# Row statistics of the second tile in a fused cross-attention and mixture-of-LoRA kernel: bn_stats on VectorE, or a summing addition and centred squares

## Chip, cores and metric

One Trainium2 chip, eight cores, each running the same program on its own 1024 rows. The metric is the device time in microseconds of the slowest core. No core talks to another.

## The reference

```python
x = x + xattn(layernorm(x), ctx, ctx, mask, Wq, Wk, Wv, Wo)   # x: 4 x 2048 x 512 fp32, ctx: 4 x 154 x 512
x = x + ffn(layernorm(x), W1, b1, A1, B1, R1, W2, b2, A2, B2, R2)

def layernorm(x, eps=1e-5):
    m = mean(x); v = var(x); return (x - m) / sqrt(v + eps)    # over the 512 features of a row
def xattn(q_in, k_in, v_in, mask, ...):     # 16 heads of 32, 154 keys
    p = softmax(where(mask == 0, -inf, q k^T / sqrt(32))); return (p v) Wo^T
def ffn(x, ...):                            # hidden size 2048
    return mole(relu(mole(x, W1, b1, A1, B1, R1)), W2, b2, A2, B2, R2)
def mole(x, W, b, A, B, R):                 # 3 experts of rank 8, softmax gates
    return x W + b + (1/8) * sum_e gate_e(x) * (x A_e) B_e
```

## The kernel before

Each core has two tiles of 512 rows (TILES = 2), each tile four blocks of 128 rows (s = 0 to 3). Matrix products are made from fp32 operands cut into a high and a low part (HI, LO), three partial products each: ScalarE copies the high part (`copy`, L1019), VectorE or GpSimd subtracts to get the low part (`less`, L1322). Everything is written by hand for five engines: each engine has one instruction list, in the order in which the calls stand in its block, and semaphores tie them together. An engine runs its list strictly in order, so a call that waits holds up all calls behind it.

Three stages follow one another. First attention for both tiles, in 32 units. Then what is called the passage here: the last product of attention for tile 1 (`stage(("Y", 1, s, ...))`, twelve matmuls for each block), the second layer norm of tile 1, and the first hidden pair (p = 0, 1) of the feed-forward part. Then a loop over the other pairs p of hidden blocks, in which TensorE alternates seven products `p1` to `p7` (six matmuls each, L731) with eight `f2` (twelve matmuls of 270 columns each, L893) for every pair. These seven products are a Strassen-like scheme over four blocks called C11, C21, C12, C22; C12 and C22 belong to tile 1.

In the passage, for each block s of tile 1: VectorE adds the product in PSUM to the row block (`take` for Y, L1424), then `ffn_stats(1, s)` runs `bn_stats` (L1379), `bn_aggr` (L1381) and the addition of eps (L1388); GpSimd raises to the power -1/2 (`power`, L1803); VectorE makes `x_shift` (`shift`, L1400); ScalarE writes the normed block (`norm_x`, L1144); TensorE transposes it (`turn_x`, L688); ScalarE and VectorE take it apart (`take_x`), and VectorE, ScalarE and GpSimd (`x_ops`, L1925, L1927) build from it the operands T1 to T4 and B22 with their high and low parts (`take_op1`, `take_op2`, `take_ops34`). `later_of` and `z1(1)` are products with these operands and wait for all four blocks of T1 (`xop1_lo`). `p1(1)` waits for the four additions `add_y(0, 0, s)` (L1656). `p2` starts when ScalarE has copied the result of `p1` (`keep`). `z1(1)`, `turn_z(2)`, `route(2)` on VectorE with one exponential on ScalarE, `turn_zs(2)` and `copy_zs(2)` are the gates of tile 1; `f1_lora` of C12 and C22 in pair 0 wait for them.

The squares, exponentials, copies and ReLUs all run as ACTIVATE on ScalarE. The statistics of tile 0 and those ahead of attention are `bn_stats` too and are not touched.

The changed kernel calls `tensor_tensor_reduce` for the addition; before has one such call, in `read_scores`:

```python
last = nc.vector.tensor_tensor_reduce(
    out=probs[:, u % DEPTH, h, :], in0=score_bank[h // 2][:, cols], in1=bias[:, t, s, :],
    scale=rstd[:, t, s:s + 1], scalar=NO_KEY, op0=ALU.add, op1=ALU.min,
    accum_out=neg_top[:, u % DEPTH, h:h + 1])
```

Of the kernel before, what the change touches and what calls it, by code (L numbers as in the profile page):

```python
# [225 lines left out]
def build(nc, xT, x, ctx, mask, Wq, Wk, Wv, Wo, Wf, AR12, Bb, out):  # L226
    with ExitStack() as stack:
        def sem(name):
            return stack.enter_context(nc.semaphore(name))
# [9 lines left out]
        x_shift = mem.place("x_shift", [P, SUB], F32)  # L239
        stats = mem.place("stats", [P, 6], F32)  # L240
# [150 lines left out]
        x0_kept, shift_ready, x_step, x_pooled = sem("x0_kept"), sem("shift_ready"), sem("x_step"), sem("x_pooled")  # L391
        xop1_hi, xop1_lo = sem("xop1_hi"), sem("xop1_lo")
# [89 lines left out]
        with nc.Block() as block:  # L482
# [73 lines left out]
            def _(pe):  # L556
# [392 lines left out]
                f2(0, 0, 0)  # L949
                turn_x(1, 2, d_bank)  # L950
                f2(0, 0, 1)
# [16 lines left out]
                f1_lora(1, C22)  # L968
# [48 lines left out]
            def _(act):  # L1017
# [121 lines left out]

                def norm_x(s):  # L1140
# [108 lines left out]
                probs_hi(ALL_UNITS - 1)  # L1249
                keep(1)  # L1250
                gate_exps(1)
# [22 lines left out]
                take_ops34(1)  # L1274
                w2_high(1)
                take_op2(3)
                w1_high(1, ORDER[1])
                relu(1, C11)
                copy_z(2)
                take_ops34(2)  # L1280
                w1_high(1, ORDER[2])
                gate_exps(2)
                w1_high(1, ORDER[3])
                take_ops34(3)
                copy_zs(2)
                copy_minus()
                relu(0, C12)
                relu(0, C22)
                relu(1, C21)
                w1_high(2, ORDER[0])  # L1290
                relu(1, C22)
                w1_high(2, ORDER[1])
                relu(1, C12)
                w1_high(2, ORDER[2])
                w1_high(2, ORDER[3])
                for p in range(1, PAIRS - 1):
# [15 lines left out]
                copy_z(4)  # L1312
                gate_exps(4)
                copy_zs(3)
# [4 lines left out]
            def _(dve):  # L1319
# [76 lines left out]

                def shift(s):

                    dve.wait_ge(rstd_done, ATT_VARS + subs(1, s))
                    nc.vector.tensor_scalar(x_shift[:, s:s + 1], moments[:, TILES + 1, s, 0:1],  # L1400
                                            rstd[:, TILES + 1, s:s + 1], -1.0, ALU.mult, ALU.mult).then_inc(shift_ready, 1)
# [7 lines left out]
                def take(a):  # L1409
# [8 lines left out]
                    if a[0] == "Y":  # L1418
                        _, t, s, _ = a
                        if s == 0:  # L1420
# [3 lines left out]
                        nc.vector.tensor_tensor(xrow[t][:, s, 0:D], bank_of(a[:3])[:, :], xrow[t][:, s, 0:D],  # L1424
                                                ALU.add).then_inc(y1_added, 1)
# [297 lines left out]
                take_op2(2)  # L1723
                result(1, C11)
                take_op2(3)
                take_ops34(0)
                w1_low(1, ORDER[1])
                take_ops34(1)
                route(2)
                w1_low(1, ORDER[2])  # L1730
                take_ops34(2)
                take_ops34(3)
                result(0, C12)
                relu(1, C11)
                w1_low(1, ORDER[3])
                result(0, C22)
                relu(0, C12)
                u2(1)
                w2_low(1)
                relu(0, C22)  # L1740
                u3(1)
                result(1, C21)
                u4(1)
                result(1, C22)
# [258 lines left out]
```

## Time and profile before

| what | us |
|---|---|
| time, median of 3 runs | 358.46 |
| lowest and highest run | 357.94, 374.68 |
| the profiled execution's own time | 358.25 |
| its span, slowest core (core 6) | 356.4 |
| spans of the other cores | 352.5 to 354.5 |
| TensorE busy (matmuls) | 337.5 |
| VectorE busy | 268.2 |
| ScalarE busy | 178.7 |
| GpSimd busy | 126.3 |

The span runs from the first to the last instruction of the core; the execution's own time is 1.85 us longer. Start times in the rows below count from the start of the span of core 6. Busy time of matmuls is modelled at their ends, so a row of several matmuls is longer by a few tenths of a microsecond than the distance to the next row's start.

### The profile page before, as it was taken

To read this page: it belongs to the slowest core of one execution; us is meant where nothing else is said; L and a number is where in the kernel's file an instruction comes from. 1 tells how busy PE (TensorE), PEld (TensorE's weight loads), DVE (VectorE), ACT (ScalarE), POOL (GpSimd) and SP (SyncE) were. 2 spreads that over 40 slices of the span, in tenths; PEclk is the share of its full clock that TensorE was granted. 3 is DMA by queue.
4 is the path that set the end of the run, shared out by engine and by line. 5 is a ranking of instruction groups with operands and counts; after the bars stand their busy time and mean duration, and the time that the engine had idled before them with its cause. 6 is when DMAs were issued, how large, how long until landed. Compare 5 with 4: busy or idle time off the path is not lost.

```text
span 356.4 us, 5970 instructions; the slowest of 8 cores (352.5 to 356.4 us)
## 1 busy us (share of the span) xinstructions
PE 337.5 (95%) x1931; PEld 293.0 (82%) x1931; DVE 268.2 (75%) x713; ACT 178.7 (50%) x501; POOL 126.3 (35%) x160
## 2 busy tenths in 40 slices
PE   7679998999999999999889999999999999999996
PEld 7567886778888777888558899899898999999874
DVE  3789699998979995489579769296593874946746
ACT  1768899999978898226443142032330323212120
POOL 9147958777665665146500400300302003000000
PEclk9889999999999999999999999999999999999999
DMA  7961808300003011106000100303003011020006
GB/s 149 305 238 38 196 6 241 115 2 0 1 3 123 1 53 66 59 1 185 2 0 11 51 0 0 123 0 111 13 2 121 2 60 62 2 66 0 0 2 235
DMA packets 14703, 23.56 MB, mean 66 GB/s; under 512 B 3568, under 2 KB 5872, under 8 KB 14192
## 3 DMA queue, kind: packets, MB, share of 16 engines
q1 hardware_dynamic: 14672, 23.17, 21.9%
q8 instruction: 16, 0.26, 0.3%
q14 instruction: 15, 0.12, 0.1%
HBM read 20.28 MB, written 2.10 MB: 63 GB/s over the span
## 4 chain that ended last, share of the span: by engine, by line
PE 72%; DVE 10%; ACT 6%; DMA 5%; issue 3%; POOL 2%; SPq 1%; DVEq 0%; POOLq 0%; ACTq 0%
PE banks L893 22%; PE banks L731 22%; PE banks L660 15%; PE banks L888 3%; DMA b_raw<-Bb 3%; DVE probs L1478 3%; ACT probs L1123 2%; PE banks L573 2%; PE banks L753 2%; DMA ctx_raw<-ctx 2%; PE banks L583 2%; PE banks L703 1%; DVE xrow L1656 1%; DVE pT L1322 1%; SPq L506 1%
## 5 line engine op out<-in xcount | busy, mean ns | idle before, releaser
L893 PEld LDWEIGHTS banks<-w2s,hid 128*128 128x128 f32 x576 | 76.3, 189 | 2.6
L893 PE MATMUL banks<-w2s,hid 128*128 128x270 f32 x576 | 77.5, 289 | 0.0
L1918 POOL TENSOR_TENSOR w_raw<-w_raw 128x256 f32<-128x256 f32 x28 | 22.0, 786 | 119.3 <-DMA w_raw<-Wf 117.6
L1656 DVE TENSOR_TENSOR xrow<-banks,xrow 128x540 f32<-128x540 f32 (+1 forms) x64 | 45.0, 710 | 19.0 <-PE banks L893 18.5
L1216 ACT ACTIVATE hid<-hid_raw 128x512 fp32r<-128x512 f32 x32 | 20.1, 632 | 75.8 <-DVE hid_raw L1538 75.8
L1123 ACT ACTIVATE probs<-probs,neg_top 128x154 f32<-128x154 f32 x128 | 52.6, 419 | 3.0 <-DVE neg_top L1478 2.9
L731 PE MATMUL banks<-xops,w1s 128*128 128x512 f32 x210 | 52.6, 392 | 0.0
L731 PEld LDWEIGHTS banks<-xops,w1s 128*128 128x128 f32 x210 | 38.7, 188 | 7.2
L1478 DVE CUSTOM_DVE_ANT_0 probs<-banks,bias,rstd 128x154 f32<-128x154 f32 x128 | 40.6, 373 | 3.5 <-PE banks L573 2.1
L1538 DVE TENSOR_TENSOR hid_raw<-banks,sum 128x512 f32<-128x512 f32 x32 | 21.8, 684 | 27.3 <-PE banks L753 27.1
L1872 POOL TENSOR_TENSOR normed<-probs,inv_total 128x512 f32<-128x512 f32 x32 | 33.5, 1046 | 22.8 <-DVE inv_total L1487 22.5
L573 PE MATMUL banks<-keys,qT 128*128 128x308 f32 x128 | 27.3, 322 | 5.3 <-DVE qT L1322 2.6
L573 PEld LDWEIGHTS banks<-keys,qT 128*128 128x128 f32 x128 | 20.3, 188 | 12.1 <-DVE neg_top L1478 6.4
L1019 ACT ACTIVATE sum<-banks 128x512 f32<-128x512 f32 x9 | 5.4, 597 | 43.1 <-PE banks L731 43.1
L660 PE MATMUL banks<-xnT,wq 128*128 128x512 f32 x96 | 25.1, 405 | 0.0
L1123 ACT ACTIVATION_READ_ACCUMULATOR probs<-probs,neg_top 128x1 f32 x128 | 25.1, 196 | 0.0
L660 PE MATMUL banks<-pT,vals 128*128 128x512 f32 x96 | 24.5, 399 | 0.5 <-DVE pT L1322 0.5
L1322 DVE TENSOR_TENSOR pT<-banks,pT 128x512 fp32r<-128x512 f32 x32 | 21.9, 683 | 3.2 <-ACT pT L1019 2.9
L1592 DVE SCALAR_TENSOR_TENSOR hid<-hid_raw,hid 128x512 fp32r<-128x512 f32 x32 | 21.9, 700 | 2.3 <-ACT hid L1216 1.4
L660 PE MATMUL banks<-wo,oT 128*128 128x512 f32 x96 | 23.3, 395 | 0.0
L731 PE MATMUL banks<-xnT,w1s 128*128 128x512 f32 x84 | 21.9, 396 | 0.5 <-DVE xrow L1656 0.5
L660 PEld LDWEIGHTS banks<-pT,vals 128*128 128x128 f32 x96 | 17.4, 188 | 4.3 <-DVE pT L1322 0.9
(150 smaller groups left out, 611.9 us busy)
## 6 DMA issues: line engine op xcount, KB each, us to landing
w_raw<-Wf SPq DMA_DIRECT2D x16, 512.0 KB, 4.2
out<-xrow SPq DMA_DIRECT2D x8, 256.0 KB, 2.2
wq_raw<-Wq SPq DMA_DIRECT2D x4, 256.0 KB, 11.4
wk_raw<-Wk SPq DMA_DIRECT2D x4, 256.0 KB, 10.7
xT_raw<-xT SPq DMA_DIRECT2D x4, 256.0 KB, 8.4
xrow<-x SPq DMA_DIRECT2D x4, 256.0 KB, 11.4
wv_raw<-Wv SPq DMA_DIRECT2D x1, 1024.0 KB, 15.1
xT_raw<-xT SPq DMA_DIRECT2D x1, 1024.0 KB, 7.3
```

What stands on the lines that cost most here:

```text
L573: last = pe.matmul(score_bank[p][:, 0:PAIR], qT[:, g % 2, p, s * P:(s + 1) * P], keys[:, g, p, j, :], start=(j == HI), stop=(j == LO))
L660: last = pe.matmul(place[:, 0:cols], *pairs[n], start=(n == 0), stop=(n == len(pairs) - 1))
L731: last = pe.matmul(place[:, :], weights(i, c), moving(k, c), start=(start and n == 0), stop=(read and n == 5))
L893: done = pe.matmul(y_place(p, t, s)[:, half, 0:DZ // 2], rows, w2(p, i, b)[:, cols], start=(i == 0 and m == 0), stop=(i == 1 and m == 2))
L1123: last = nc.scalar.activation(own, own, ACT.Exp, bias=neg_top[:, u % DEPTH, h:h + 1], scale=-1.0, accum_out=total[:, u % DEPTH, h:h + 1])
L1322: return nc.vector.tensor_tensor(place, whole, raw(high), ALU.subtract)
L1478: last = nc.vector.tensor_tensor_reduce(out=probs[:, u % DEPTH, h, :], in0=score_bank[h // 2][:, cols], in1=bias[:, t, s, :], scale=rstd[: ...
L1538: nc.vector.tensor_tensor(place[:, :], psum[:, :], other[:, :], ALU.add).then_inc(done, 1)
L1592: nc.vector.scalar_tensor_tensor(out=hid(p, block)[:, LO, :], in0=whole(p, block), scalar=0.0, in1=raw(hid(p, block)[:, HI, :]), op0=ALU.m ...
L1656: nc.vector.tensor_tensor(rows, psum, rows, ALU.add).then_inc(y2_added, 1)
L1872: nc.gpsimd.tensor_tensor(own[:, 0:HG * P].rearrange("p (h k) -> p h k", h=HG), probs[:, u % DEPTH, :, 0:P], inv.to_broadcast([P, HG, P]), ...
L1918: nc.gpsimd.tensor_tensor(own[:, to, :], own[:, one, :], own[:, two_, :], op).then_inc(w1_sums, 1)
```

## The change

In the second tile the addition on VectorE becomes a `tensor_tensor_reduce` that also gives the sum of each row. VectorE makes the negative mean from it, ScalarE computes the squares of (x - mean) with their sum (its full output goes to `x1_normed`, which `norm_x` overwrites later), and VectorE makes var + eps. `bn_stats` and `bn_aggr` are gone for this tile. In addition the calls of the passage stand in a new order on TensorE, ScalarE, VectorE and GpSimd, the loop over pairs has a new order on TensorE and VectorE, and two calls at the end change places. No DMA is added or moved. The diff, without the three new [128, 4] tiles and the two new semaphores:

```diff
@@ TensorE
                 stage(TAIL[6])
                 turn_x(1, 1, e_bank)
                 f2(0, 0, 0)
+                f2(0, 0, 1)
                 turn_x(1, 2, d_bank)
-                f2(0, 0, 1)
                 f2(0, 0, 2)
                 f2(0, 0, 3)
                 turn_x(1, 3, e_bank)
                 p1(1)
-                later_of(0)
                 p2(1)
                 z1(1)
+                later_of(0)
                 turn_z(2)
                 later_of(1)
                 turn_zs(2)
+                f1_lora(0, C22)
                 f1_lora(0, C12)
                 p6(1)
-                f1_lora(0, C22)
                 p7(1)
                 p5(1)
+                f1_lora(1, C22)
                 p4(1)
-                f1_lora(1, C22)
                 f2(0, 1, 0)
...
                 for p in range(1, PAIRS - 1):
+                    p1(p + 1)
                     p5(p + 1)
+                    f2(p, 0, 0)
+                    p2(p + 1)
+                    f2(p, 0, 1)
+                    p7(p + 1)
                     p6(p + 1)
-                    f2(p, 0, 0)
-                    p1(p + 1)
-                    f2(p, 0, 1)
-                    p2(p + 1)
-                    p7(p + 1)
+                    f1_lora(p + 1, C22)
                     f2(p, 0, 2)
-                    f1_lora(p + 1, C22)
                     p4(p + 1)
                     f2(p, 0, 3)
                     f2(p, 1, 0)
...
                 f2(p, 1, 0, True)
-                f2(p, 1, 1, True)
                 lora2(0, 0)
                 lora2(0, 1)
                 lora2(0, 2)
+                f2(p, 1, 1, True)
@@ ScalarE
+                def x_squares(s):
+                    act.wait_ge(mean_ready, s + 1)
+                    act.wait_ge(p_full, ALL_UNITS)
+                    nc.scalar.activation(x1_normed[:, s, :], xrow1[:, s, 0:D], ACT.Square,
+                                         bias=minus_mean[:, s:s + 1], scale=1.0,
+                                         accum_out=square_sum[:, s:s + 1]).then_inc(squares_summed, 1)
...
                 relu(0, C21)
+                x_squares(0)
+                x_squares(1)
                 norm_x(0)
+                x_squares(2)
                 take_x(0, d_bank)
+                w1_high(1, ORDER[0])
                 norm_x(1)
                 take_x(1, e_bank)
+                x_squares(3)
                 norm_x(2)
+                take_x(2, d_bank)
+                take_op2(0)
+                take_op2(1)
                 take_op1(0)
-                take_op2(0)
-                take_x(2, d_bank)
-                w1_high(1, ORDER[0])
-                take_op2(1)
+                take_op2(2)
+                norm_x(3)
                 take_op1(1)
-                norm_x(3)
+                take_x(3, e_bank)
                 take_ops34(0)
-                take_op2(2)
                 take_op1(2)
-                take_x(3, e_bank)
+                take_ops34(1)
                 keep(2)
+                take_op2(3)
                 take_op1(3)
...
@@ VectorE
+                def x_mean(s):
+                    dve.wait_ge(y1_added, subs(1, s))
+                    nc.vector.tensor_scalar(minus_mean[:, s:s + 1], row_sum[:, s:s + 1], -1.0 / D, None,
+                                            ALU.mult).then_inc(mean_ready, 1)
+                def x_variance(s):
+                    dve.wait_ge(squares_summed, s + 1)
+                    nc.vector.tensor_scalar(var_eps[:, TILES + 1, s:s + 1], square_sum[:, s:s + 1], 1.0 / D, EPS,
+                                            ALU.mult, ALU.add).then_inc(var_done, 1)
...
-                        nc.vector.tensor_tensor(xrow[t][:, s, 0:D], bank_of(a[:3])[:, :], xrow[t][:, s, 0:D],
-                                                ALU.add).then_inc(y1_added, 1)
+                        nc.vector.tensor_tensor_reduce(
+                            out=xrow1[:, s, 0:D], in0=bank_of(a[:3])[:, :], in1=xrow1[:, s, 0:D], scale=1.0,
+                            scalar=0.0, op0=ALU.add, op1=ALU.add, accum_out=row_sum[:, s:s + 1]).then_inc(y1_added, 1)
...
                 take(TAIL[2])
-                result(0, C21)
                 result(0, C11)
                 relu(0, C11)
+                result(0, C21)
                 take(TAIL[3])
-                ffn_stats(1, 0)
                 relu(0, C21)
+                x_mean(0)
+                take(TAIL[4])
+                x_mean(1)
+                x_variance(0)
                 shift(0)
-                take(TAIL[4])
-                ffn_stats(1, 1)
                 take(TAIL[5])
+                x_mean(2)
+                x_variance(1)
                 shift(1)
-                ffn_stats(1, 2)
+                x_variance(2)
                 take_x(0, d_bank)
+                take(TAIL[6])
+                x_mean(3)
                 shift(2)
-                take(TAIL[6])
-                ffn_stats(1, 3)
+                add_y(0, 0, 0)
+                x_variance(3)
                 take_x(1, e_bank)
-                add_y(0, 0, 0)
                 shift(3)
-                take_op1(0)
                 add_y(0, 0, 1)
                 take_x(2, d_bank)
+                take_op1(0)
                 add_y(0, 0, 2)
                 w1_low(1, ORDER[0])
                 add_y(0, 0, 3)
                 take_op2(0)
                 take_op1(1)
                 take_op2(1)
+                take_op2(2)
                 take_x(3, e_bank)
                 take_op1(2)
                 take_op1(3)
...
                 take_ops34(3)
+                take_op2(3)
+                relu(1, C11)
                 result(0, C12)
-                relu(1, C11)
+                relu(0, C12)
+                result(0, C22)
+                u2(1)
                 w1_low(1, ORDER[3])
...
                 for p in range(1, PAIRS - 1):
                     add_y(p, 0, 0)
                     result(p + 1, C11)
-                    add_y(p, 0, 1)
                     relu(p + 1, C11)
                     u2(p + 1)
+                    add_y(p, 0, 1)
                     u3(p + 1)
+                    add_y(p, 0, 2)
                     u4(p + 1)
                     result(p + 1, C22)
-                    add_y(p, 0, 2)
...
                     result(p + 1, C21)
+                    relu(p + 1, C21)
                     add_y(p, 1, 1)
-                    relu(p + 1, C21)
                     result(p + 1, C12)
@@ GpSimd
                 power(TILES + 1, 0, ATT_VARS + subs(1, 0))
                 power(TILES + 1, 1, ATT_VARS + subs(1, 1))
+                x_ops(0)
                 power(TILES + 1, 2, ATT_VARS + subs(1, 2))
                 power(TILES + 1, 3, ATT_VARS + subs(1, 3))
-                x_ops(0)
                 x_ops(1)
```

## Rows read from the trace of the kernel before

**Rows 1.** The page, busy time of each engine with its share of the span.

```profile
PE 337.5 (95%) x1931; PEld 293.0 (82%) x1931; DVE 268.2 (75%) x713; ACT 178.7 (50%) x501; POOL 126.3 (35%) x160
```

**Rows 2.** Busy time by stretch: start:end, length, then each engine, clock, DMA.

```profile
143.00:168.00 25.00, 24.66 (x140) 21.35 (x138) 19.00 (x47) 9.93 (x21) 10.70 (x14) 1.00 0.28 86
168.00:191.00 23.00, 19.79 (x87) 14.60 (x88) 16.75 (x39) 9.07 (x19) 4.89 (x7) 1.00 0.01 3
...
214.00:237.00 23.00, 23.00 (x147) 21.07 (x146) 15.73 (x25) 6.09 (x11) 2.96 (x4) 1.00 0.15 48
...
329.00:356.00 27.00, 24.02 (x135) 20.00 (x133) 17.58 (x42) 3.84 (x8) 0.00 (x0) 1.00 0.21 78
```

**Rows 3.** TensorE in order of time: start, length, what, [idle before, releaser].

```profile
157.30 2.99 PE L660 MATMUL banks<-wo,oT 128*128 128x512 f32 x12
160.13 0.60 PE L688 MATMUL banks<-ident,x_normed 128*128 128x128 f32 x4
...
167.07 0.60 PE L688 MATMUL banks<-ident,x_normed 128*128 128x128 f32 x4
168.16 1.67 PE L731 MATMUL banks<-xnT,w1s 128*128 128x512 f32 x6 [0.50 <-DVE xrow L1656]
171.46 3.03 PE L731 MATMUL banks<-xops,w 128*128 128x512 f32 x12 [1.63 <-DVE xops L1322]
...
179.56 0.46 PE L711 MATMUL banks<-ident,z_rows 66*128 66x66 f32 x4 [0.68 <-ACT z_rows L1019]
182.92 0.64 PE L718 MATMUL banks<-ident,zs 128*96 128x128 f32 x4
184.24 0.50 PE L753 MATMUL banks<-zsT,b1s 96*128 96x512 f32 x1 [0.68 <-ACT zsT L1019]
...
190.77 1.67 PE L893 MATMUL banks<-w,hid 128*128 128x270 f32 x12
```

**Rows 4.** Groups by line and shape: count, busy us, mean ns, idle before.

```profile
L1478 DVE CUSTOM_DVE_ANT_0 probs<-banks,bias,rstd 128x154 f32<-128x154 f32 x128 | 40.6, 373 | 3.5 <-PE banks L573 2.1 <-POOL rstd L1803 0.9 <-ACT probs L1123 0.5
...
L1123 ACT ACTIVATION_READ_ACCUMULATOR probs<-probs,neg_top 128x1 f32 x128 | 25.1, 196 | 0.0
...
L1379 DVE BATCH_NORM_STATS2 stats<-xrow 128x6 f32<-128x512 f32 x12 | 8.3, 689 | 2.2 <-POOL xrow L1856 2.0
...
L1144 ACT ACTIVATE x_normed<-xrow,x_shift,rstd 128x512 f32<-128x512 f32 x4 | 3.2, 810 | 3.9 <-DVE x_shift L1400 3.8
...
L1381 DVE BATCH_NORM_AGGREGATE moments<-stats 128x2 f32<-128x6 f32 x16 | 2.9, 182 | 0.6
...
L1424 DVE TENSOR_TENSOR xrow<-banks,xrow 128x512 f32<-128x512 f32 x4 | 2.8, 689 | 0.6 <-PE banks L660 0.6
...
L1511 DVE TENSOR_TENSOR xops_raw<-banks,xops_raw 128x256 f32<-128x256 f32 x4 | 1.6, 410 | 0.0
...
L1019 ACT ACT_TABLE_LOAD x1 | 1.3, 1283 | 0.7 <-PEq L1996 0.7
...
L1388 DVE TENSOR_SCALAR var_eps<-moments 128x1 f32<-128x1 f32 x8 | 1.2, 154 | 0.3
```

**Rows 5.** VectorE in order of time, same columns as Rows 3.

```profile
151.70 0.69 DVE L1424 TENSOR_TENSOR xrow<-banks,xrow 128x512 f32<-128x512 f32 x1
...
168.03 1.08 DVE L1322 TENSOR_TENSOR xops<-xops_raw,xops 128x256 fp32r<-128x256 f32 x3
...
170.80 1.39 DVE L1322 TENSOR_TENSOR xops<-xops_raw,xops 128x256 fp32r<-128x256 f32 x2 [0.36 <-ACT xops L1019]
```

**Rows 6.** ScalarE in order of time.

```profile
155.10 0.82 ACT L1144 ACTIVATE x_normed<-xrow,x_shift,rstd 128x512 f32<-128x512 f32 x1 [3.83 <-DVE x_shift L1400]
...
169.87 0.60 ACT L1019 ACTIVATE sum<-banks 128x512 f32<-128x512 f32 x1 [1.78 <-PE banks L731]
```

**Rows 7.** GpSimd in order of time.

```profile
156.87 0.55 POOL L1803 TENSOR_TENSOR rstd<-var_eps,minus_half 128x1 f32<-128x1 f32 x1 [2.06 <-DVE var_eps L1388]
...
162.75 0.75 POOL L1925 TENSOR_TENSOR xops_raw<-xops_raw,x_turned 128x256 f32<-128x256 f32 x1
```

More of the change, by code:

```diff
@@ L239, in build @@
         x_shift = mem.place("x_shift", [P, SUB], F32)
+        row_sum = mem.place("row_sum", [P, SUB], F32)
+        minus_mean = mem.place("minus_mean", [P, SUB], F32)
+        square_sum = mem.place("square_sum", [P, SUB], F32)
         stats = mem.place("stats", [P, 6], F32)
@@ L391, in build @@
         x0_kept, shift_ready, x_step, x_pooled = sem("x0_kept"), sem("shift_ready"), sem("x_step"), sem("x_pooled")
+        mean_ready, squares_summed = sem("mean_ready"), sem("squares_summed")
         xop1_hi, xop1_lo = sem("xop1_hi"), sem("xop1_lo")
@@ L1249, in _ @@
                 probs_hi(ALL_UNITS - 1)
+                gate_exps(1)
                 keep(1)
-                gate_exps(1)
                 copy_zs(1)
@@ L1255, in _ @@
                 relu(0, C21)
+                x_squares(0)
+                x_squares(1)
                 norm_x(0)
+                x_squares(2)
                 take_x(0, d_bank)
+                w1_high(1, ORDER[0])
                 norm_x(1)
                 take_x(1, e_bank)
+                x_squares(3)
                 norm_x(2)
+                take_x(2, d_bank)
+                take_op2(0)
+                take_op2(1)
                 take_op1(0)
-                take_op2(0)
-                take_x(2, d_bank)
-                w1_high(1, ORDER[0])
-                take_op2(1)
+                take_op2(2)
+                norm_x(3)
                 take_op1(1)
-                norm_x(3)
+                take_x(3, e_bank)
                 take_ops34(0)
-                take_op2(2)
                 take_op1(2)
-                take_x(3, e_bank)
+                take_ops34(1)
                 keep(2)
+                take_op2(3)
                 take_op1(3)
-                take_ops34(1)
+                take_ops34(2)
                 w2_high(1)
-                take_op2(3)
+                relu(1, C11)
                 w1_high(1, ORDER[1])
-                relu(1, C11)
                 copy_z(2)
-                take_ops34(2)
                 w1_high(1, ORDER[2])
                 gate_exps(2)
-                w1_high(1, ORDER[3])
                 take_ops34(3)
                 copy_zs(2)
+                relu(0, C12)
+                w1_high(1, ORDER[3])
                 copy_minus()
-                relu(0, C12)
                 relu(0, C22)
-                relu(1, C21)
                 w1_high(2, ORDER[0])
                 relu(1, C22)
+                relu(1, C21)
                 w1_high(2, ORDER[1])
-                relu(1, C12)
                 w1_high(2, ORDER[2])
                 w1_high(2, ORDER[3])
+                relu(1, C12)
                 for p in range(1, PAIRS - 1):
@@ L1312, in _ @@
                 copy_z(4)
+                copy_zs(3)
                 gate_exps(4)
-                copy_zs(3)
                 copy_zs(4)
@@ L1722, in _ @@
                 take_op1(3)
-                take_op2(2)
                 result(1, C11)
-                take_op2(3)
                 take_ops34(0)
@@ L1728, in _ @@
                 take_ops34(1)
+                w1_low(1, ORDER[2])
                 route(2)
-                w1_low(1, ORDER[2])
                 take_ops34(2)
                 take_ops34(3)
+                take_op2(3)
+                relu(1, C11)
                 result(0, C12)
-                relu(1, C11)
+                relu(0, C12)
+                result(0, C22)
+                u2(1)
                 w1_low(1, ORDER[3])
-                result(0, C22)
-                relu(0, C12)
-                u2(1)
+                u3(1)
+                relu(0, C22)
+                result(1, C22)
                 w2_low(1)
-                relu(0, C22)
-                u3(1)
+                add_y(0, 1, 0)
                 result(1, C21)
                 u4(1)
-                result(1, C22)
-                relu(1, C22)
-                add_y(0, 1, 0)
                 w1_low(2, ORDER[0])
@@ L1750, in _ @@
                 add_y(0, 1, 1)
+                relu(1, C22)
+                relu(1, C12)
                 w1_low(2, ORDER[1])
                 add_y(0, 1, 2)
-                add_y(0, 1, 3)
-                relu(1, C12)
                 w1_low(2, ORDER[2])
                 w1_low(2, ORDER[3])
+                add_y(0, 1, 3)
                 for p in range(1, PAIRS - 1):
@@ L1779, in _ @@
                         w1_low(p + 2, ORDER[2])
+                    relu(p + 1, C22)
+                    relu(p + 1, C12)
                     add_y(p, 1, 2)
-                    relu(p + 1, C12)
-                    relu(p + 1, C22)
                     if p + 2 < PAIRS:
```

5 lines of the change are left out of this document (3 added, 2 removed).

## The prediction

> **What bounds the kernel now.** I read the page first: TensorE is busy 95% of the span, VectorE 75%, ScalarE 50% [rows 1]. Then busy time by stretch, because an average over the stages says nothing about one of them [rows 2]. In a stretch of the loop over pairs TensorE is busy for 23.00 of 23.00 us, at the full granted clock. From 143 to 168 us, where the statistics of tile 1 lie, it is busy for 24.66 of 25. Only from 168 to 191 us does it stand still: 19.79 of 23. In the last stretch the 3 us without TensorE are the last addition and the output. So a change of order or of VectorE's load can only give back what is idle between 167 and 191 us; the loop has nothing to give. The third view, TensorE in order of time, names these places [rows 3]: 0.50 us ahead of p1(1) at 168.16 (it waits for add_y(0, 0, 3)), 1.63 ahead of later_of(0) at 171.46 (the low part of T1 of the last block), 0.68 ahead of turn_z(2) at 179.56 (copy of z by ScalarE), 0.68 ahead of the lora product at 184.24 (copy of zs). Together 3.49 us, or 1% of the time. That is the ceiling of the gain; 2% would be 7.2 us.
>
> Where do the statistics stand in this? While they run TensorE always has work in its queue: turn_x(1, 3) starts at 167.07 without a wait, behind the fourth f2. The bn_stats chain of before is off the path, except that it fills VectorE's list, and VectorE's list is late afterwards: from 168.03 three differences of operands run in front of take_x(3), and the last low part of T1 starts at 170.80 after a wait for ScalarE, whose copy for p1 (keep, 0.60 us at 169.87) stands ahead of the copy of T1 [rows 5, 6]. So the wait of 1.63 us is one of order, not of bn_stats.
>
> **The statistics, part by part.** Removed from VectorE, four times: bn_stats 0.689, bn_aggr 0.182, eps 0.154 = 1.03 us, 4.1 in all [rows 4]. Added, four times: x_mean and x_variance, each a one-column operation, 0.154 by the row of eps: 0.31 us. The summing addition replaces an addition of 0.689. The trace has this instruction only at 154 columns and with another second operation: 0.373 us. A plain addition of two such operands costs 0.410 at 256 columns and 0.689 at 512, 1.09 ns for a column, so 0.299 at 154; the summing form costs 0.074 more there, and 0.76 at 512 if that is a fixed price. Bounds: 0.69 (sum for free) and 1.24 (the whole 0.373 grows with the columns). I take 0.76, because the fixed price is what separates the nearest two forms. VectorE gets 4 x (1.03 - 0.31 - 0.07) = 2.6 us lighter, at 1.24 us only 0.7.
>
> ScalarE gets four squares of 512 columns. The nearest row is norm_x, 0.810 with two per-row operands, and an accumulator read is 0.196 [rows 4]: 0.9 for a square with overlap, bounds 0.7 and 1.0, 3.6 us in all. ScalarE is busy 9.9 of 25 us between 143 and 168 [rows 2], and idle for 3.83 us before norm_x(0) [rows 6], so its load is covered; what counts is the length of the chain for one block. Before: addition at 151.70, norm_x(0) at 155.10, normed at 155.92 [rows 5, 6], with turn_x(1, 0) some 1 us later, behind the third Y product (it ends at the start of the row at 157.30). After, for block 0: addition to 152.46, relu(0, C21) to 153.1, mean 153.25, square to 154.1; x_variance(0) stands behind the second addition, which can't start before 154.4, and behind x_mean(1): 155.45; GpSimd 0.55 [rows 7]: 156.05; shift 156.25; norm_x, behind x_squares(1): 157.1. TensorE arrives at 156.95 to 157.1. The cover is used up: 0 to 0.15 us of wait. For block 1: third addition to 157.9, x_mean(2), x_variance(1) 158.15, rstd 158.75; on ScalarE x_squares(2), take_x(0) and w1_high(1, 0) (moved ahead, 0.5 us) are before norm_x(1), which so ends at 160.5; TensorE comes out of the fourth Y product at about 160.4 (160.13 in the modelled row, and late by what block 0 cost) and waits 0.15 to 0.4. In block 2, x_ops(0) on GpSimd (two operations of 0.75) is moved ahead of power(2); the rstd comes 1.5 us later, about 162.3, and shift(2) holds VectorE until then, with add_y(0, 0, 0), x_variance(3), take_x(1) and shift(3) queued behind. But f2(0, 0, 0) only ends at 162.5, and turn_x(1, 2) now stands behind f2(0, 0, 1): covered. In block 3 norm_x(3) is moved behind take_op2(2), which waits for VectorE's take_x(2): it ends near 167.4, and the fourth f2 near 167.45. Covered by less than 0.1. I take 0.3 us for all four, bounds 0 and 1.2 (the summing addition at 1.24 and the squares at 1.0 lengthen each link by 0.6 at most, and only blocks 0 and 1 pass that on). The 0.50 ahead of p1 stays: the fourth addition begins when the fourth f2 ends, whatever VectorE had done before.
>
> **The order on TensorE behind p1(1).** p2 is moved to directly behind p1. It needs keep: the copy starts 1.71 us after p1 did and takes 0.60 [rows 3, 6]; a product's six matmuls are issued in 1.4, so TensorE waits for one copy, which in the rows at 179.56 and 184.24 is 0.68 of idle time. I take 0.68. The order of before hid it behind the wait for T1. z1(1) comes next, at about 172.4. The low part of T1 of block 3: VectorE goes through four differences of 0.33 (168.03 row: three in 1.08) from 168.4, take_x(3) until 170.75, ScalarE's take_op1(3) until about 171.4, the difference until 171.8. So the 1.63 goes, with 0.5 us of slack, at the price of the 0.68. turn_z(2) stood directly behind z1(1); now later_of(0), 2.8 us, is between, and the copy of z (0.6) is hidden: 0.68 goes. turn_zs(2) still stands behind turn_z(2) and later_of(1), 3.36 us later as before. The copy of zs ahead of the lora products is exposed as before, 0.68. Behind it stand f1_lora(0, C22), f1_lora(0, C12), p6, p7, p5: VectorE after the gates has two ops34 of 0.61, op2(3) 0.33, relu(1, C11) 0.61, result(0, C12) 0.61, then relu(0, C12), which waits for ScalarE's ReLU (0.7), and result(0, C22): 4.7 us after turn_zs started, and p5 comes 4.6 to 4.7 after it. p7 and p6 are covered, p5 waits 0 to 0.2; I take 0.15. What stands behind relu(0, C12) on VectorE's list, u2, has 1.2 us until p4. Sum of this stretch: before 1.63 + 0.68 + 0.68 = 2.99; after 0.68 + 0.68 + 0.15 = 1.51. Saved 1.48.
>
> **The loop.** For each pair: products 1.4 us, f2 1.5 [rows 3]. With p1 first, p2 comes 2.9 us after p1 is issued, behind p5 and f2(p, 0, 0); keep needs 0.9 of it. u2 now waits for p6 at about 10.2 us of the pair; p4 needs it at 12.0, slack 0.9. add_y(p, 0, 1) stands behind u2 and is needed at 13.6: slack 1.9. relu(C21) ahead of add_y(p, 1, 1) waits for ScalarE and leaves f2(p, 1, 3) 0.7 of slack. VectorE is busy 15.7 of 23 us, ScalarE 6.1 [rows 2], so nothing piles up. 0 us, bounds 0 and 0.1 per pair. The end: lora2(0, 0) to (0, 2) need copy_zs(3), which is moved ahead of gate_exps(4), and TensorE has the same work and no idle time there: 0.
>
> **Sum.** 358.25 + 0.3 - 1.48 = 357.07; the median of the runs is 0.2 above the profiled execution, which is less than I can resolve. I predict 357.0.
>
> **A rule that speaks against it.** The trace shows one table load on ScalarE, 1.28 us, at the start, and exponentials, copies and ReLUs run behind it without another [rows 4]. Square hasn't run. If it isn't in the loaded table, a load stands ahead of x_squares(0), in ScalarE's idle 3.83 us, and one ahead of the exponential of route(2), which is on the chain of the gates: it costs 0 if the engine can load while it waits, else 1.28. That gives 357.0 + 1.3 = 358.3. The Trainium skill, "ScalarE: Activation LUTs", section "Table sets: the hidden batching unit", says that functions are loaded in named sets, with cheap ones in every set as filler, and asks to batch by set. By its section "What ACT_TABLE_LOAD costs" a switch is about 2.66 us with its drain, which would make this case about 359.7, an estimate from that page. No row of before shows Square with either outcome.
>
> **Rivals.** (a) No change, 358.2 (357.8 to 358.8): the idle time only moves, by the table load above or because z1(1) waits for T1 after all: if the chain take_x(3), take_op1(3) runs 0.5 us later than I put it, each further 0.1 us costs 0.1. For it: VectorE has one more difference ahead of take_x(3) than before. Against it: p2 lies in between. (b) Slower, 359.7 (358.7 to 361): the chain addition, mean, square, variance, rstd, shift, norm over four engines becomes the bound at turn_x(1, s). Place: the four turns between 157 and 167 us; price: what x_normed(s) is later than TensorE. I reckon 0.3 in sum; from 1.8 us in sum the gain is used up, and 0.8 a turn makes 3.2, so 358.25 - 1.48 + 3.2 = 360; where two turns are late it is 358.4. For it: three covers of under 0.15 us, GpSimd's x_ops(0) before power(2), in-order queues with three engines waiting for each other. Against it: TensorE's f2 of 1.5 us are between the turns. (c) More is gained, 355.5 (354.8 to 356.1): no turn waits, VectorE's 2.6 us reach add_y(0, 0, 3) so that 0.50 goes too, and the copy for p2 is shorter than I think. Against it: that addition waits for f2. (d) The loop waits once in each of six pairs, from 0.9 us of slack upwards: 0.3 each gives 358.8, 1 us each 363.
>
> **How the numbers follow.** Chances: forecast (356.3 to 357.8) 0.57; (a) 0.17; (b) 0.10; (c) 0.12; (d) 0.04. The range of 8 in 10 holds the forecast, (a), most of (c) and the near end of (b): 355.3 to 359.2. 2% is 7.2 us, about what a measurement of this kernel can tell from no change. Faster than that would need more than all idle time between 143 and 356 us: 0.01. Slower needs the far ends of (b) or (d): 0.03. Within: 0.96.
>
> **What would show it.** Right: between turn_zs and p1 TensorE idle in two pieces near 0.68, none of 1.63; turns late by tenths; the summing addition near 0.76 us; squares near 0.8 with a read behind; no second table load; f2(0, 1, 0) near 189.5 instead of 190.77; loop stretches at 23.00 of 23.00. Wrong: idle time ahead of the transposes of x_normed, ahead of z1(1), a table load before the second tile's exponential, or idle time in each pair.

## Result and the profile after

| | before | after |
|---|---|---|
| median, us (20 runs each) | 358.36 | 357.34 |
| ratio of after to before, 95% interval | | 0.9976 [0.9967, 0.9985] |
| profiled execution's span, slowest core, us | 356.4 | 355.5 |

The change makes the kernel 0.24% faster, some 0.9 us; forecast were 357.0 us and "within 2%". A few runs in which a whole die had a lower clock are left out of the ratios.

Busy time by stretch of the changed kernel answers to [rows 2]:

```profile
143.00:168.00 25.00, 24.95 (x141) 21.31 (x139) 15.82 (x48) 12.56 (x27) 10.33 (x14) 1.00 0.29 85
168.00:191.00 23.00, 21.16 (x98) 15.70 (x97) 18.60 (x39) 11.47 (x23) 5.74 (x7) 1.00 0.01 4
...
214.00:237.00 23.00, 23.00 (x145) 20.99 (x145) 15.88 (x26) 6.20 (x11) 3.27 (x4) 1.00 0.15 48
```

From 143 to 168 us VectorE (third engine column) is 3.2 us lighter and ScalarE 2.6 heavier. Part of that is only moved into the next stretch, where VectorE is 1.9 heavier; its total on the page falls by 2.0 us, from 268.2 to 266.2. TensorE's busy time in the second stretch rises from 19.79 to 21.16 us. TensorE in order of time, after, answers to [rows 3]:

```profile
157.26 0.66 PE L692 MATMUL banks<-ident,x_normed 128*128 128x128 f32 x4
157.68 2.98 PE L664 MATMUL banks<-wo,oT 128*128 128x512 f32 x12
160.54 0.66 PE L692 MATMUL banks<-ident,x_normed 128*128 128x128 f32 x4
...
167.53 0.60 PE L692 MATMUL banks<-ident,x_normed 128*128 128x128 f32 x4
168.51 1.66 PE L735 MATMUL banks<-xnT,w1s 128*128 128x512 f32 x6 [0.38 <-DVE xrow L1686]
170.85 1.67 PE L735 MATMUL banks<-xnT,w1s 128*128 128x512 f32 x6 [0.69 <-ACT sum L1023]
...
173.53 2.02 PE L707 MATMUL banks<-xops,ar 128*66 128x512 f32 x8
175.38 2.94 PE L735 MATMUL banks<-xops,w 128*128 128x512 f32 x12
178.16 0.41 PE L715 MATMUL banks<-ident,z_rows 66*128 66x66 f32 x4
178.38 3.03 PE L735 MATMUL banks<-xops,w 128*128 128x512 f32 x12
181.46 0.64 PE L722 MATMUL banks<-ident,zs 128*96 128x128 f32 x4
182.78 0.73 PE L757 MATMUL banks<-zsT,b1s 96*128 96x512 f32 x2 [0.68 <-ACT zsT L1023]
183.36 4.61 PE L735 MATMUL banks<-xops,w1s 128*128 128x512 f32 x18
...
189.68 1.68 PE L897 MATMUL banks<-w,hid 128*128 128x270 f32 x12
```

The 1.63 us ahead of later_of(0) and the 0.68 ahead of turn_z(2) are gone, the 0.69 for keep is new, and the 0.68 for zs has stayed. The wait ahead of p1 is 0.38 instead of 0.50. The 18 matmuls p6, p7, p5 take 4.61 us; where p5 does not wait they take 4.27 (below), so 0.34 of hidden wait is in that row.

Attention ends at another moment in each execution: the first Y product starts between 146.9 and 150.1 us in the kernels below. I therefore count from that start (148.76 before, 148.89 after) to a few marks, the last of which is the last addition on VectorE (at 353.06 and 352.31):

| mark, us from the start of Y(1, 0) | before | after | step |
|---|---|---|---|
| turn_x(1, 0) | 8.18 | 8.37 | +0.19 |
| turn_x(1, 1) | 11.37 | 11.65 | +0.28 |
| turn_x(1, 3) | 18.31 | 18.64 | +0.33 |
| p1(1) | 19.40 | 19.62 | +0.22 |
| first lora product of pair 0 | 35.48 | 33.89 | -1.59 |
| f2(0, 1, 0) | 42.01 | 40.79 | -1.22 |
| last addition | 204.30 | 203.42 | -0.88 |

The -0.88 at the end agrees with the ratio. It doesn't depend on the core: the last mark lies between 204.20 and 204.30 on the eight cores before, and between 203.33 and 203.42 after. So 1.81 us are gained between p1 and the lora products; 0.22 are lost ahead of p1, 0.37 up to f2(0, 1, 0), and 0.34 net in the loop and behind.

The new operations, grouped by line and shape (mean ns behind the comma), answer to [rows 4]:

```profile
L1148 ACT ACTIVATE x_normed<-xrow,minus_mean 128x512 f32<-128x512 f32 x4 | 2.9, 725 | 2.6 <-DVE minus_mean L1416 2.6
...
L1453 DVE CUSTOM_DVE_ANT_0 xrow<-banks,xrow 128x512 f32<-128x512 f32 x4 | 2.7, 674 | 2.0 <-PE banks L664 2.0
...
L1023 ACT ACT_TABLE_LOAD x1 | 1.3, 1283 | 0.7 <-PEq L2030 0.7
...
L1148 ACT ACTIVATION_READ_ACCUMULATOR x_normed<-xrow,minus_mean 128x1 f32 x4 | 0.7, 186 | 0.0
...
L1416 DVE TENSOR_SCALAR minus_mean<-row_sum 128x1 f32<-128x1 f32 x4 | 0.6, 151 | 0.1
...
L1453 DVE DVE_READ_ACCUMULATOR2_ANT row_sum<- 128x1 f32 x4 | 0.3, 81 | 0.0
```

The summing addition is 0.674 and its read 0.081, 0.75 together, against 0.76 forecast. But the two overlap, as VectorE in order of time shows:

```profile
160.69 0.69 DVE L1453 CUSTOM_DVE_ANT_0 xrow<-banks,xrow 128x512 f32<-128x512 f32 x1 [0.31 <-PE banks L664]
161.31 0.08 DVE L1453 DVE_READ_ACCUMULATOR2_ANT row_sum<- 128x1 f32 x1
161.43 0.15 DVE L1416 TENSOR_SCALAR minus_mean<-row_sum 128x1 f32<-128x1 f32 x1
```

x_mean, which needs the sum, starts 0.74 us after the addition did; before, bn_stats started 0.72 after the plain addition (151.70 and 152.42). So the sum costs the chain next to nothing. The square is 0.725 with a read of 0.186; from its start to the end of the read it is 0.82 (153.83 to 154.65), against 0.9 forecast. There is one table load, as before.

### The profile page after: what moved, and what is told of

Its sections match the earlier page's. It is cut to its first block, busy times and chain, and to the rows that moved or that the text cites. A ratio compares the mean times of both kernels' runs of the same rounds, so it can differ in the third digit from the quotient of the medians.

```text
span 355.5 us, 5982 instructions; the slowest of 8 cores (352.4 to 355.5 us)
## 1 busy us (share of the span) xinstructions
PE 338.2 (95%) x1931; PEld 292.8 (82%) x1931; DVE 266.2 (75%) x713; ACT 183.2 (52%) x509; POOL 128.4 (36%) x160
## 4 chain that ended last, share of the span: by engine, by line
PE 74%; DVE 11%; DMA 4%; ACT 4%; POOL 3%; issue 2%; SPq 2%; DVEq 0%; POOLq 0%; ACTq 0%
PE banks L897 23%; PE banks L735 22%; PE banks L664 15%; DVE probs L1508 4%; DMA wk_raw<-Wk 4%; PE banks L892 3%; PE banks L577 2%; PE banks L757 2%; PE banks L587 2%; DVE pT L1338 2%; ACT probs L1127 1%; PE banks L707 1%; SPq L494 1%; DVE xrow L1686 1%; POOL wk L1845 1%
## 5 line engine op out<-in xcount | busy, mean ns | idle before, releaser
L1952 POOL TENSOR_TENSOR w_raw<-w_raw 128x256 f32<-128x256 f32 x28 | 24.2, 865 | 116.0 <-DMA w_raw<-Wf 114.3
L1622 DVE SCALAR_TENSOR_TENSOR hid<-hid_raw,hid 128x512 fp32r<-128x512 f32 x32 | 23.4, 745 | 9.9 <-ACT hid L1228 9.8
L1568 DVE TENSOR_TENSOR sum<-banks,sum 128x512 f32<-128x512 f32 x21 | 14.3, 683 | 12.2 <-PE banks L735 12.2
```

Source lines behind the costliest of these rows:

```text
L1568: nc.vector.tensor_tensor(place[:, :], psum[:, :], other[:, :], ALU.add).then_inc(done, 1)
L1622: nc.vector.scalar_tensor_tensor(out=hid(p, block)[:, LO, :], in0=whole(p, block), scalar=0.0, in1=raw(hid(p, block)[:, HI, :]), op0=ALU.m ...
L1952: nc.gpsimd.tensor_tensor(own[:, to, :], own[:, one, :], own[:, two_, :], op).then_inc(w1_sums, 1)
```

## The experiments

All are compared with the kernel before, on the chip they ran on. "Marks" are distances from the start of Y(1, 0), as above: to f2(0, 1, 0) and to the last addition. Each experiment has 5 to 12 runs.

| kernel | ratio [95%] | marks |
|---|---|---|
| before | 1 | 42.01, 204.30 |
| the change | 0.9976 [0.9967, 0.9985] | 40.79, 203.42 |
| e1 statistics alone | 1.0021 [1.0010, 1.0033] | 42.49, 204.72 |
| e2 orders alone | 0.9984 [0.9969, 1.0000] | 40.77, 203.40 |
| e3 change, old loop | 0.9972 [0.9958, 0.9986] | 40.76, 202.99 |
| e4 two moved calls | 0.9967 [0.9954, 0.9980] | 40.16, 202.41 |
| e5 e4, p6 first | 0.9963 [0.9949, 0.9977] | 40.26, 202.83 |
| e6 squares twice | 0.9996 [0.9981, 1.0011] | 41.50, 204.13 |
| e7 repaired | 0.9961 [0.9946, 0.9977] | 40.24, 202.97 |
| e8 e7, p6 first | 0.9972 [0.9959, 0.9985] | 40.38, 203.13 |
| e9 e7 and w1_low early | 0.9947 [0.9933, 0.9961] | 40.25, 202.32 |
| e10 e4 again | 0.9954 [0.9938, 0.9971] | 40.23, 202.45 |
| e11 the change again | 0.9979 [0.9966, 0.9991] | 40.75, 203.39 |

e1 to e4 ran in one job, e5 to e8 in one, e9 to e11 in one. Repeats of one kernel (e4 and e10, the change and e11) differ by 0.04 in the last mark; their ratios differ between jobs by up to 0.0013.

**e1, statistics alone.** ffn_stats replaced in the old orders; ScalarE's squares go ahead of or behind the norms as they fit. VectorE's list, cut short and put on one line:

```diff
-ffn_stats(1, 0); relu(0, C21); shift(0); take(TAIL[4]); ffn_stats(1, 1); take(TAIL[5]); shift(1)
+x_mean(0); relu(0, C21); x_variance(0); shift(0); take(TAIL[4]); x_mean(1); x_variance(1); take(TAIL[5]); shift(1)
```

> The kernel before with only the new statistics (summing addition, x_mean, x_squares, x_variance, the new shift) put where ffn_stats and norm_x stand; every other call keeps its old place. Theory (the gain is one of TensorE's order, the statistics were hidden): the three waits of 1.63, 0.68 and 0.68 us behind p1(1) stay, the turns are 0 to 0.6 us late because each block passes through four engines; 358.3 to 359.0 us, no gain. Rival (VectorE's lighter load is what gains): about 357.3 us, and the wait ahead of later_of(0) falls by 1 us or more.

Measured: slower, by 0.21%. The three waits behind p1(1) are as before (1.6, 0.7, 0.7), and the one ahead of p1 is doubled (0.97 us for 0.50). TensorE's waits in this kernel (us in total, times, longest), then VectorE in order of time:

```profile
PE banks L735 <- DVE xops L1338: 1.6, 1, 1.6
PE banks L735 <- DVE xrow L1686: 1.0, 1, 1.0
PE banks L715 <- ACT z_rows L1023: 0.7, 1, 0.7
PE banks L757 <- ACT zsT L1023: 0.7, 1, 0.7
```

```profile
155.31 0.15 DVE L1422 TENSOR_SCALAR var_eps<-square_sum 128x1 f32<-128x1 f32 x1 [0.88 <-ACT x_normed L1148]
...
159.06 0.22 DVE L1429 TENSOR_SCALAR x_shift<-minus_mean,rstd 128x1 f32<-128x1 f32 x1 [0.66 <-POOL rstd L1837]
...
162.44 0.21 DVE L1429 TENSOR_SCALAR x_shift<-minus_mean,rstd 128x1 f32<-128x1 f32 x1 [0.66 <-POOL rstd L1837]
...
165.58 1.10 DVE L1338 TENSOR_TENSOR w1s<-w_raw,w1s 128x512 fp32r<-128x512 f32 x1
```

VectorE has less to compute and stands still instead: 0.5 to 1.1 us for each answer of ScalarE or GpSimd. It comes to the third addition of add_y 0.22 us later than before (17.49 against 17.27 from the start of Y). Between the third and the fourth stands w1_low(1, ORDER[0]), which here takes 1.10 us beside GpSimd's operations, and 0.82 before (row 166.65 below). Together p1 is 0.49 later, on each of the eight cores. The theory was right that nothing is gained. It expected the loss at the turns; these are on time (8.17 and 11.38), and the loss lay at p1.

**e2, orders alone.** bn_stats back on VectorE where x_mean stands, no squares, all new orders.

> The changed kernel with bn_stats, bn_aggr and eps back on VectorE for tile 1 and no squares; all orders are the new ones. Theory: the turns are on time again (0.3 to 0.4 us back), VectorE's 2.6 us more are hidden behind TensorE's work, the waits behind p1(1) are as in the changed kernel; 356.8 to 357.4 us, as fast as the changed kernel or 0.1% faster. Rival (the new orders need the lighter VectorE): 358 us or more, with a wait ahead of z1(1) or of p5(1).

Marks 40.77 and 203.40, level with the change's 40.79 and 203.42; its ratio, 0.9984, is not apart from the change's. The statistics are worth 0.0 to 0.1 us in the new orders: 0.02 by these marks, 0.10 by the medians of the eight cores (203.49 and 203.39). But turn_x(1, 0) is late here too, at 8.50 with 0.17 us of wait, against 8.37 in the change and 8.18 before. So the theory's second half falls: the lateness of the turns comes from the orders (the new places of calls ahead of norm_x), not from the chain over four engines. e1 shows the same from the other side: the chain in the old orders, and turns on time.

**e3, old loop.** The change with the loop of before on TensorE and VectorE.

> The changed kernel with the loop over pairs in the order of before, on TensorE and VectorE. In the trace a pair took 22.96 us before and 23.00 after, and the first last-pair f2 waits about 0.27 us after the change for an addition. Theory (the new loop order costs some tenths at the end and in the pairs): 356.8 to 357.1 us, the first f2 of the last pair without a wait. Rival (these tenths are noise of single executions): 357.3 us, no difference.

The last mark falls by 0.43 us; the ratio, 0.9972, can't tell that from the change. The chain of waits shows the first f2 of the last pair at 1.39 us as before, where the change has:

```profile
332.70 3.05 PE banks L897 x24
335.75 0.01 issue
335.76 1.66 PE banks L892 x6
```

The 0.27 are explained by VectorE in order of time in the changed kernel: two relu calls (0.69 each, the second waiting for ScalarE) now stand ahead of add_y(6, 1, 2), which so starts at 335.00, at least 0.7 us after its f2, and the next f2 needs it at 335.76.

```profile
333.60 1.47 DVE L1622 SCALAR_TENSOR_TENSOR hid<-hid_raw,hid 128x512 fp32r<-128x512 f32 x2
335.00 1.51 DVE L1686 TENSOR_TENSOR xrow<-banks,xrow 128x540 f32<-128x540 f32 x2
```

The six pairs took 137.73 us before and 138.00 after; no row shows idle time in them. From the first f2 of one pair to that of the next it is 22.95, 22.97, 22.93, 22.98, 22.93 us before and 22.94, 23.05, 22.94, 23.05, 22.94 after: every second pair is 0.07 to 0.08 longer. It is so on all eight cores of the change, e2 and e11, and on none of before, e3 and e4, so it comes with the new order of the loop. What in that order costs it is open. The busy time of a stretch (23.00 of 23.00 in both kernels) doesn't show it.

**e4 and e10, two moved calls.** The kernel before with this alone:

```diff
                 p1(1)
-                later_of(0)
                 p2(1)
                 z1(1)
+                later_of(0)
                 turn_z(2)
```

> The kernel before with one thing changed: on TensorE p2(1), z1(1) stand directly behind p1(1) and later_of(0) behind them. No other engine's order, no statistics changed. Theory: the wait of 1.63 us gives way to one of about 0.68 for keep, the 0.68 ahead of turn_z(2) goes, so 1.3 to 1.6 us less idle time and 356.9 to 357.2 us: the whole gain of the change from two moved calls. Rival (the orders of ScalarE and VectorE must go with it): the copy of z or the sum of C11 is late on ScalarE and VectorE, and the time is 357.8 to 358.4 us.

> The kernel before with the two moved calls, again, on the same chip as the changed kernel. Theory: ratio to before 0.994 to 0.9965, and lower than the changed kernel's in the same job by 0.002 to 0.004. Rival: level with the changed kernel.

TensorE's waits in e4 between 140 and 356 us:

```profile
PE banks L731 <- ACT sum L1019: 0.7, 1, 0.7
PE banks L753 <- ACT zsT L1019: 0.7, 1, 0.7
PE banks L731 <- DVE xrow L1656: 0.5, 1, 0.5
```

The same waits go and the same one comes as in the change, and nothing is lost elsewhere: -1.89 and -1.85 us to the last addition, ratios 0.9967 and 0.9954. The theory had 1.3 to 1.6 less idle time, which is a little short. With e11 in the same job as e10:

> The changed kernel again, on the same chip. Theory: ratio to before 0.997 to 0.9985, higher than the two moved calls.

0.9954 [0.9938, 0.9971] against 0.9979 [0.9966, 0.9991]: two moved calls give twice what the whole change gives. The intervals touch slightly; the marks, 202.45 against 203.39, are clearly apart.

**e6, squares twice.**

> The changed kernel with each square made twice on ScalarE, the second waiting for the first (about 0.75 us more in each of the four chains); the outputs are the same. Theory (in the new orders the chain of blocks 0 and 1 has no cover left at turn_x(1, 0) and turn_x(1, 1)): these turns are later by 0.5 to 0.9 us each in the sum of 0.8 to 1.3, and the time is above the changed kernel by that, ratio to before 1.000 to 1.001. Rival (ScalarE's idle time of 3.8 us covers it): no change, ratio 0.997 to 0.998.

turn_x(1, 0) waits 0.57 us and comes at 8.89 instead of 8.37; turn_x(1, 1) at 12.40 instead of 11.65; the last mark is 0.71 later, the ratio 0.9996.

```profile
158.03 0.66 PE L693 MATMUL banks<-ident,x_normed 128*128 128x128 f32 x4 [0.57 <-ACT x_normed L1160]
158.44 3.00 PE L665 MATMUL banks<-wo,oT 128*128 128x512 f32 x12
161.54 0.66 PE L693 MATMUL banks<-ident,x_normed 128*128 128x128 f32 x4
```

So the cover of the chain was indeed used up: of 0.75 us more in each link, 0.7 reach the end, about once for all four blocks and not once for each; that is a little less than the 0.8 to 1.3 expected. ScalarE's idle time did not cover it.

**e5, e7, e8, e9.** e5 puts p6(1) ahead of the lora products to cover the copy of zs. e7 is e3 with x_variance(0) ahead of take(TAIL[4]), norm_x(0) ahead of x_squares(1), w1_high(1, ORDER[0]) behind norm_x(1), and result(0, C22) ahead of relu(0, C12). e8 adds e5's step to e7, with take_op2(3) ahead of the gates on VectorE. e9 is e7 with

```diff
 add_y(0, 1, 1)
+w1_low(2, ORDER[1])
 relu(1, C22)
 relu(1, C12)
-w1_low(2, ORDER[1])
```

> The kernel before with the two moved calls (p2(1) and z1(1) directly behind p1(1)) and, on TensorE, p6(1) ahead of f1_lora(0, C12) instead of behind it; bn_stats and all other orders as before. Theory (every exposed wait for ScalarE's copy can be covered by a ready product): the 0.68 us ahead of the first lora product goes, so 0.5 to 0.7 us below the kernel with two moved calls, ratio to before 0.994 to 0.996. Rival (the covered time comes back as a wait of p7, p5 or p4 for the sums behind C12): ratio 0.996 to 0.998, with a new wait of 0.5 us or more ahead of p7, p5 or p4.

> The changed kernel with the loop order of before and three repairs: x_variance(0) ahead of take(TAIL[4]) on VectorE with norm_x(0) ahead of x_squares(1) on ScalarE; w1_high(1, ORDER[0]) behind norm_x(1); result(0, C22) ahead of relu(0, C12) on VectorE. Theory (what the change lost against the two moved calls are four small waits, named by these places): the first two turns come 0.3 to 0.4 us earlier, p5(1) 0.3 earlier, no wait at the last pair; ratio to before 0.995 to 0.9965, level with the kernel with two moved calls. Rival (the statistics themselves cost the difference): ratio 0.997 to 0.998.

> As the repaired kernel, with p6(1) ahead of both lora products on TensorE and take_op2(3) moved ahead of the gates on VectorE, so that its operand is ready. Theory: 0.5 to 0.7 us below the repaired kernel, ratio to before 0.993 to 0.995, level with the kernel before with the same three moved calls, since bn_stats is hidden there. Rival (the new statistics free VectorE for something that then counts): 0.5 us or more below that kernel.

> The repaired kernel (new statistics, loop of before, the first two turns and p5 repaired) with w1_low(2, ORDER[1]) on VectorE ahead of relu(1, C22) and relu(1, C12), as before the change; in the repaired kernel the first p5 of the loop waited 0.47 us for it. Counted from the start of the first product of Y to the last addition on VectorE, before took 204.30 us, the change 203.42, two moved calls 202.41, the repaired kernel 202.97. Theory (the statistics are worth nothing where the order is right, and cost nothing): 202.4 to 202.6, level with the two moved calls. Rival (bn_stats off VectorE still gains something): 202.0 or less.

e5: the wait came back one product later, as its rival said (e8: 0.78 there):

```profile
183.33 0.63 PE L753 MATMUL banks<-zsT,b1s 96*128 96x512 f32 x2
184.51 4.56 PE L731 MATMUL banks<-xops,w1s 128*128 128x512 f32 x18 [0.55 <-DVE hid_raw L1538]
```

p7 needs the sum of C12, which VectorE can only make after the lora product. p6 can fill one of the two holes, and before it filled the second. In e5 a further 0.21 us of wait for an addition stands ahead of f2(0, 1, 3), so it ends 0.4 us behind e4. e8 has 0.9972, where 0.993 to 0.995 was expected.

e7: turn_x(1, 0) is at 8.17, turn_x(1, 1) at 11.38, and p6, p7, p5 take 4.27 us, all as before the change and with the new statistics; but the loop's first p5 then waited 0.47 us for w1_low(2, ORDER[1]), so that e7 ends 0.5 behind the two moved calls:

```profile
184.35 4.27 PE L735 MATMUL banks<-xops,w1s 128*128 128x512 f32 x18
...
198.87 1.39 PE L735 MATMUL banks<-xops,w1s 128*128 128x512 f32 x5 [0.47 <-DVE w1s L1338]
```

The difference made by w1_low took 1.23 us on VectorE instead of 0.68. On one of the eight cores of this execution it took 0.68; there p5 does not wait, and the last mark is 202.48 instead of 202.95 to 203.03 (more in the last section).

e9 takes the wait away: 0.9947, median 355.40 against 357.54 for before. It is the fastest version, 0.3% faster than the change in the same job with intervals apart; the two moved calls (e10, 0.9954) are not apart from it. Its last mark, 202.32, lies in reach of e10's 202.45 with bn_stats and old orders: the theory's 202.4 to 202.6 was missed by 0.08, the rival's 202.0 by 0.32. The small difference is real, as on the eight cores e9 has 202.21 to 202.32 and e10 202.41 to 202.49, but it is one of orders: it lies between f2(0, 1, 0) and the first product of the loop, 7.92 us in e9 and 8.09 in e10, and e2, with bn_stats and the new orders, has 7.92 as well.

## Why the prediction was right where it was, and where not

- **The bound.** Idle time of TensorE between 167 and 191 us is what could be given back. Right: e4 gives it back with TensorE's list alone.
- **The order behind p1(1).** Forecast 2.99 to 1.51 of idle time, 1.48 saved. Measured from p1(1) to f2(0, 1, 0): 22.61 to 21.17 us, 1.44 saved. The pieces are as forecast (0.69, 0, 0.68) except p5(1): "p5 waits 0 to 0.2; I take 0.15" was 0.34, from VectorE waiting 0.70 for ScalarE's relu with result(0, C22) behind it. e7 shows the place: with the two swapped the row is 4.27. The waits freed came out about 0.2 larger than the idle time shown. The place is turn_z(2): from the start of the last eight matmuls of z1(1) it took 2.68 us to the next matmul before and 1.85 after (173.53 to 175.38), so its wait of 0.68 was worth 0.83. First the row of before, then VectorE's wait in the change:

```profile
176.88 2.00 PE L703 MATMUL banks<-xops,ar 128*66 128x512 f32 x8
```

```profile
184.95 0.69 DVE L1622 SCALAR_TENSOR_TENSOR hid<-hid_raw,hid 128x512 fp32r<-128x512 f32 x1 [0.70 <-ACT hid L1228]
```

- **The turns.** Forecast 0.3 late, measured 0.28 at turn_x(1, 1), 0.33 at turn_x(1, 3) and 0.22 at p1. The size was right and half the reason. e2 has the lateness with bn_stats, and e1 and e7 have the new statistics with turns on time, so it is the places of the calls (x_variance(0) behind the second addition, x_squares(1) and w1_high ahead of the norms), and not the way over four engines. e6 shows that in these orders the chain has no cover left.
- **The wait ahead of p1.** The prediction kept the 0.50, as "the fourth addition begins when the fourth f2 ends, whatever VectorE had done before". It is 0.38 after. The addition follows on VectorE directly behind w1_low(1, ORDER[0]) in both kernels, and that difference was longer before; first before, then after:

```profile
166.65 0.82 DVE L1322 TENSOR_TENSOR w1s<-w_raw,w1s 128x512 fp32r<-128x512 f32 x1
167.40 0.71 DVE L1656 TENSOR_TENSOR xrow<-banks,xrow 128x540 f32<-128x540 f32 x1
```

```profile
167.14 0.68 DVE L1338 TENSOR_TENSOR w1s<-w_raw,w1s 128x512 fp32r<-128x512 f32 x1
167.74 0.72 DVE L1686 TENSOR_TENSOR xrow<-banks,xrow 128x540 f32<-128x540 f32 x1
```

  So VectorE's list held p1 there, and e1's p1, later by 0.49, shows it too.
- **The statistics.** "VectorE gets 2.6 us lighter", hidden by TensorE: e2 against the change is 0.0 to 0.1 us, so the load was hidden; the page's total fell by 2.0. What the prediction did not say is that the statistics cost 0.4 us in the old orders (e1), 0.27 of it through the longer w1_low.
- **The loop and the end**, taken as 0, were the step that failed: 0.27 over six pairs and 0.27 at f2(7, 0, 0), less 0.18 in the f2 of pair 0 for tile 1. I had followed the slack of a pair in the middle of the loop. In the last pair add_y(6, 1, 2) is needed at once by f2(7, 0, 0), and its new place behind two relu calls was not followed. e3 gives 0.43 of this back.
- **Square and the tables.** No second load, rival (a) by that road is out. By "ScalarE: Activation LUTs" of the Trainium skill, section "Table sets: the hidden batching unit", functions share a load within a set, and here Square and the exponentials ran on one load of 1.28 us; the 359.7 of a switch was not met.
- **The sum.** Forecast -1.18 us, measured -0.88 to the last addition. Off were the loop and end (+0.36) and p5 (+0.19); against them stand the turns (-0.08) and the larger gain behind p1 (about -0.2). That 357.0 came within 0.4 of the measured 357.34 is in part luck, as the misses point in opposite directions.

## What to carry to other kernels

When TensorE is busy all along but for a few waits, look up which call in its own list makes each wait, and move that one first: two calls gave 0.3 to 0.5%, and the rest of this change gave about half of that back. Taking work off an engine whose list is in order pays nothing if the replacement makes the engine wait for answers of others; issue the answer-dependent step as late as its reader allows, with ready work in between. Where a wait appears behind a moved call, look at the length of the operation waited for and not only at its place: in e7 and e1 it had grown by 0.55 and 0.27 us beside GpSimd. Follow the last round of a loop by itself, since what is needed late in a middle round can be needed at once there.

## What the runs showed of the hardware

A summing addition of 512 fp32 columns from PSUM and SBUF takes 0.674 us against 0.689 for the plain one, and its read of 0.081 starts 0.62 after it, while the row of the addition still lasts. What needs the sum starts 0.73 to 0.74 after the addition did, and bn_stats behind a plain addition started after 0.72 to 0.73: the sum is nearly free.

Every wait of TensorE for one 512-column copy of ScalarE appears as 0.68 or 0.69 us of idle time, in all thirteen traces. Counted from start to start, the one ahead of turn_z(2) was worth 0.83.

VectorE's difference of 512 columns with both inputs in SBUF takes 0.68 us as a rule, and up to 1.27 where GpSimd computes at the same time. In the changed kernel's trace from 140 us on, 45 operations of VectorE with 512 columns and both inputs in SBUF (these differences and the last step of relu) don't overlap with GpSimd and take 0.68 to 0.69. Twelve overlap, and of these eight take 0.94 to 1.27 and four 0.68 to 0.69. Seven with an input in PSUM overlap too and keep 0.68 to 0.69. The cores of e7 settle which engine's start decides. First core 4, with the wait of 0.47, VectorE and then GpSimd:

```profile
197.49 1.23 DVE L1338 TENSOR_TENSOR w1s<-w_raw,w1s 128x512 fp32r<-128x512 f32 x1
```

```profile
197.32 4.12 POOL L1952 TENSOR_TENSOR w_raw<-w_raw 128x256 f32<-128x256 f32 x4 [19.20 <-DMA w_raw<-Wf]
```

Then core 1 of the same execution, without the wait:

```profile
194.52 0.68 DVE L1338 TENSOR_TENSOR w1s<-w_raw,w1s 128x512 fp32r<-128x512 f32 x1
```

```profile
194.63 4.10 POOL L1952 TENSOR_TENSOR w_raw<-w_raw 128x256 f32<-128x256 f32 x4 [19.45 <-DMA w_raw<-Wf]
```

GpSimd's row starts when a weight transfer has landed, which differs between cores. On seven cores it starts 0.13 to 0.21 us before VectorE's difference, which then takes 1.22 to 1.23; on core 1 it starts 0.11 after, and the difference takes 0.68. In e8 three cores have the first case, with 1.22 to 1.23 and 0.47 of wait. On the other five GpSimd starts at most 0.04 us before the difference, or after it; they have 0.68 to 0.69 and no wait. The Trainium skill, "GPSIMD Engine Reference", section "Specifications", has GpSimd's SBUF interfaces shared with VectorE, with contention for instructions of VectorE with two SBUF inputs; these rows agree, 1.23 against 0.68 us in one program, and so do the additions with one input in PSUM, which were not lengthened.
